# Query, key and value projections in half-batch units with split fp32r products

## The edit

A unit of work is now half a batch (512 tokens, all 256 features of queries or of keys). The weights and the turned rows are each split into a high and a low fp32r part, and every fp32 product becomes three fp32r products: high by high, low weight by high row, high weight by low row. The squared parts are the stationary operand of the norm matmuls, so that norms come out with tokens on partitions, and one maximum per half of the batches is taken over them. The inverse root of the variance is computed by GpSimd with a power, and ScalarE writes the normalised rows to a tile of their own. Four halves of x (with the expert rows in layer 1) can be in flight instead of two batches. The constant rows of the attention's query and key tiles are written by DMA instead of GpSimd memsets, the values' memset covers only the columns that stay one, and the first query and key loads of attention are issued after the fifth half instead of at the end. In layer 1 the values are copied by ScalarE. The storing tiles hold one half for queries and one for keys. The diff is cut to its core, and most removed lines are left out.

```diff
...
+    HALVES, T, W, X = 2 * B, BT // 2, S // 2, 4
+    PRODUCTS = ((0, 0), (1, 0), (0, 1))
...
+    def prepare(self, sb, raw, weights, biases, parts, x_dram, combine=None):
+        layer, T, W = self.layer, self.T, self.W
         n = f"L{layer}_"
...
+        self.weights, self.biases, self.raw = weights, biases, raw
+        self.parts = parts.rearrange("o i b (c p) t -> o i b p c t", p=P)
+        self.w = sb(n + "w", [P, 3, 2, DC, D])
+        if biases is not None:
...
+        self.stats, self.mv = sb(n + "stats", [P, T, 6]), sb(n + "mv", [P, 2, T, 2])
+        self.root, self.offset = sb(n + "root", [P, 2, T]), sb(n + "offset", [P, 2, T])
+        self.power = sb(n + "power", [P, T])
+        self.src = x_dram.rearrange("(n t p) d -> n p t d", p=P, t=T)
         if layer:
             x2_dram, self.pi, y_dram, self.rows = combine
...
+    def sync(self, e, qk):
+        for n in range(self.X):
+            self.fetch(e, n)
+            if n == 0:
...
+            self.keep_x2(e, 1)
+        for n in range(self.HALVES):
+            for op in range(2):
                 for i, made in enumerate((self.s.high, self.s.low)):
...
+    def fetch(self, e, n):
+        s, use = n % self.X, n // self.X
+        if use:
+            e.wait_ge(self.s.normed, self.T * (self.half(n) - self.X + 1))
+        if use and self.layer:
+            e.wait_ge(self.s.x2_out[s], DMA * use)
+        if self.layer:
             for k in range(2):
...
+    def keep_x2(self, e, n):
+        e.wait_ge(self.s.combined, n + 1)
+        e.dma_start(self.x2_dst[n, :, :, :], self.x[:, n % self.X, :, :]).then_inc(self.s.x2_out[n % self.X], DMA)
...
+        self.turn_pe(e, 0)
+        for n in range(self.HALVES):
+            self.qk_pe(e, n, 0)
+            if n:
+                self.norm_pe(e, n - 1, 1)
+            self.qk_pe(e, n, 1)
...
+    def turn_pe(self, e, n):
+        ps = self.m.wide(self.ring.slot(("turn", n)))
+        self.ring.wait_empty(e, ("turn", n))
+        for t in range(self.T):
+            e.wait_ge(self.s.normed, self.T * self.half(n) + t + 1)
+            for c in range(DC):
+                tr = e.transpose(ps[:, c * self.W + t * P:c * self.W + (t + 1) * P],
+                                 self.xn[:, n % 2, t, c * P:(c + 1) * P], self.m.ident[:, :])
+        tr.then_inc(self.s.turned, 1)
+    def qk_pe(self, e, n, op):
+        job = ("qk", n, op)
+        ps = self.m.wide(self.ring.slot(job))
+        self.ring.wait_empty(e, job)
+        e.wait_ge(self.s.w_low, 3 * self.layer + op + 1)
+        e.wait_ge(self.s.x_low, self.half(n) + 1)
+        last = (DC - 1, self.PRODUCTS[-1])
+        for c in range(DC):
+            for k in range(DC):
+                for i, j in self.PRODUCTS:
+                    mm = e.matmul(ps[:, c * self.W:(c + 1) * self.W],
+                                  self.w[:, op, i, k, c * P:(c + 1) * P].bitcast(FP32R),
+                                  self.xT[:, n % 2, j, k, :].bitcast(FP32R), start=(k, i, j) == (0, 0, 0),
+                                  stop=(k, (i, j)) == last)
+        mm.then_inc(self.s.qk_full, 1)
+    def v_pe(self, e, n):
+        ps = self.m.wide(self.ring.slot(("v", n)))
+        self.ring.wait_empty(e, ("v", n))
+        e.wait_ge(self.s.w_low, 3 * self.layer + 3)
+        last = (DC - 1, self.PRODUCTS[-1])
+        for t in range(self.T):
+            for k in range(DC):
+                for i, j in self.PRODUCTS:
+                    mm = e.matmul(ps[:, t * D:(t + 1) * D], self.xT[:, n % 2, j, k, t * P:(t + 1) * P].bitcast(FP32R),
+                                  self.w[:, 2, i, k, :].bitcast(FP32R), start=(k, i, j) == (0, 0, 0),
+                                  stop=(k, (i, j)) == last)
+            if t + 1 == self.T:
                 mm.then_inc(self.s.v_full, 1)
...
+    def norm_pe(self, e, n, op):
+        e.wait_ge(self.s.squared, self.unit(n, op) + 1)
+        for t in range(self.T):
+            for c in range(DC):
+                heads = slice(c * P // HD, (c + 1) * P // HD)
+                mm = e.matmul(self.norms[:, n * self.T + t, op, heads], self.square[:, op, c, t * P:(t + 1) * P],
+                              self.m.head_ones[:, :], start=True, stop=True)
         mm.then_inc(self.s.norm_full, 1)
...
         for i in range(3):
...
+            e.dma_start(self.raw[:, i, :, :],
                         self.weights[i].rearrange("(c p) n -> p c n", p=P)).then_inc(self.s.w_in, DMA)
         if self.biases is not None:
             for i in range(2):
                 e.dma_start(self.b_qk[:, i, :], self.biases[i]).then_inc(self.s.w_in, DMA)
             e.dma_start(self.b_v[:, :], across(self.biases[2], P)).then_inc(self.s.w_in, DMA)
...
+        self.wait_weights(e)
+        for i in range(3):
+            e.activation(self.w[:, i, 0, :, :].bitcast(FP32R), self.raw[:, i, :, :],
+                         ACT.Copy).then_inc(self.s.w_high, 1)
+        self.rows_act(e, 0)
...
+    def rows_act(self, e, n):
+        s = n % 2
+        e.wait_ge(self.s.rooted, self.half(n) + 1)
+        if n >= 2:
+            e.wait_ge(self.s.turned, self.half(n) - 1)
+        for t in range(self.T):
+            e.activation(self.xn[:, s, t, :], self.x[:, n % self.X, t, :], ACT.Identity,
+                         scale=self.root[:, s, t:t + 1], bias=self.offset[:, s, t:t + 1]).then_inc(self.s.normed, 1)
+    def turn_act(self, e, n):
+        ps = self.m.wide(self.ring.slot(("turn", n)))
+        e.wait_ge(self.s.turned, self.half(n) + 1)
+        if n >= 2:
+            e.wait_ge(self.s.v_full, self.half(n) - 1)
+        e.activation(self.xT[:, n % 2, 0, :, :].bitcast(FP32R), self.chunks(ps), ACT.Copy).then_inc(self.s.x_high, 1)
...
+    def high_act(self, e, n, op):
+        ps, high = self.chunks(self.m.wide(self.ring.slot(("qk", n, op)))), self.split[0][:, op, :, :]
+        e.wait_ge(self.s.qk_full, self.unit(n, op) + 1)
+        if n:
+            e.wait_ge(self.s.part_out[op], PARTS * DMA * self.half(n))
         if self.biases is None:
...
+            moved = e.activation(high.bitcast(FP32R), ps, ACT.Copy)
         else:
...
+    def square_act(self, e, n, op):
+        e.wait_ge(self.s.high, self.unit(n, op) + 1)
+        if n:
+            e.wait_ge(self.s.norm_full, self.unit(n - 1, op) + 1)
+        e.activation(self.square[:, op, :, :], self.split[0][:, op, :, :], ACT.Square).then_inc(self.s.squared, 1)
...
+    def v_act(self, e, n):
+        ps = self.m.wide(self.ring.slot(("v", n)))
+        e.wait_ge(self.s.v_full, self.half(n) + 1)
+        e.activation(self.v_of(n)[:, :, :, 0:HD], ps.rearrange("p (t h w) -> p t h w", h=H, w=HD),
+                     ACT.Copy).then_inc(self.s.v_out, 1)
...
+        pieces = chain(*(self.normalise(e, n) for n in range(self.HALVES)))
+        def prepare(k):
+            for _ in range(k):
+                next(pieces, None)
+        prepare(3)
+        for i in range(3):
+            e.wait_ge(self.s.w_high, 3 * self.layer + i + 1)
+            e.tensor_tensor(self.w[:, i, 1, :, :].bitcast(FP32R), self.raw[:, i, :, :], self.w[:, i, 0, :, :],
+                            ALU.subtract).then_inc(self.s.w_low, 1)
+        prepare(1)
+        self.turn_dve(e, 0)
+        prepare(2)
+        for n in range(self.HALVES):
+            prepare(1 if n else 0)
+            self.low_dve(e, n, 0)
+            prepare(1)
+            self.low_dve(e, n, 1)
+            if n + 1 < self.HALVES:
+                self.turn_dve(e, n + 1)
+            prepare(1 if n else 2)
+            if not self.layer:
+                self.v_dve(e, n)
+            if n == self.HALVES // 2 + 1:
+                self.norm_max(e, 0)
...
+                    e.wait_ge(steps.sem, a)
+                for i in range(self.T):
+                    t = n * self.T + i
+                    added = e.scalar_tensor_tensor(out=x[:, i, :], in0=self.rows[k][:, n % self.X, i, :],
                                                    scalar=self.pi[:, t, k:k + 1], in1=x[:, i, :],
                                                    op0=ALU.mult, op1=ALU.add)
...
                 if k:
                     added.then_inc(self.s.combined, 1)
...
+                    e.wait_ge(self.s.combined, n + 1)
+                else:
+                    a = steps.of(added)
             yield
...
+        mv = self.mv[:, n % 2, :, :]
+        if n >= 2:
+            e.wait_ge(self.s.rooted, self.half(n) - 1)
+        if n:
+            e.wait_ge(self.s.moments, self.half(n))
+        for i in range(self.T):
+            a = steps.of(e.bn_stats(self.stats[:, i, :], x[:, i, :]))
+        for i in range(self.T):
+            e.wait_ge(steps.sem, a - self.T + 1 + i)
+            aggregated = e.bn_aggr(mv[:, i, :], self.stats[:, i, :])
+            if i + 1 == self.T:
+                aggregated.then_inc(self.s.moments, 1)
+            else:
+                steps.of(aggregated)
         yield
...
+    def turn_dve(self, e, n):
```

(129 more changed lines are left out.)

316 lines of the change are left out of this document (104 added, 212 removed).

## The computation

```python
def _layernorm(x, axis=-1, eps=1e-05):
    m = jnp.mean(x, axis=axis, keepdims=True)
    v = jnp.var(x, axis=axis, keepdims=True)
    return (x - m) / jnp.sqrt(v + eps)

# block 0: attention of layernorm(x), 16 heads of 16
Q = circulant(x, wq_c, wq_b)
K = circulant(x, wk_c, wk_b)
V = circulant(x, wv_c, wv_b)
attn_logits = jnp.einsum('bqhd,bkhd->bhqk', Q, K) * scale
attn_weights = jax.nn.softmax(attn_logits, axis=-1)

# block 1: x is first the sum of the block before: x + pi-weighted outputs of two experts
proj = x @ w_in
k, v, q = jnp.split(proj, 3, axis=-1)
scores = jnp.einsum('bhqd,bhkd->bhqk', q, k) * scale
scores = scores + _tisa_bias(amplitudes, sharpness, offsets, s)[None]
weights = jax.nn.softmax(scores, axis=-1)
```

## The kernel as it stood

| what | value |
|---|---|
| device time, median of 3 | 2369.72 us |
| profiled execution, its own time / its span | 2374.94 us / 2373.2 us |
| busy over the span: PE, DVE, ACT, POOL | 87%, 50%, 58%, 29% |
| from 50 to 125 us (layer 0 projection), PE busy | 70.06 of 75 us |
| from 1540 to 1568 us (start of layer 1 projection), PE busy; DMA | 0.04 of 28 us; share 0.69, 243 GB/s |
| from 1600 to 1640 us, PE busy; DVE busy; DMA | 29.36 of 40 us; 26.36 us; share 0.96, 324 GB/s |
| from 1640 to 1690 us, PE busy; DVE busy; DMA | 44.88 of 50 us; 34.36 us; share 0.54, 208 GB/s |

### One profiled run, no edit

One profiled execution on the slowest core, in us unless ns is written; L12 is line 12 of the kernel. 1 busy time (PEld: TensorE's weight loads), 2 busy tenths in 40 slices (PEclk: granted clock), 3 DMA queues, 4 the chain that ended last, 5 costly groups with the idle time before them and its releaser, 6 DMA issues. The chain is left out here.

```text
span 2373.2 us, 37221 instructions
## 1 busy us (share of the span) xinstructions
PE 2070.4 (87%) x12235; PEld 1150.3 (48%) x12235; DVE 1176.8 (50%) x1880; ACT 1377.5 (58%) x1550; POOL 682.1 (29%) x499
## 2 busy tenths in 40 slices
PE   5989999999974579999999999858688888888897
PEld 2433333433333268888888888724322222222255
DVE  5630120302126833333333333266698898989856
ACT  2459879798863222333233323223399999999944
POOL 3000000000001042433334334130065665666622
PEclk9989999999995589999999999979899999999999
DMA  4464433543400141202221122068625344354021
GB/s 139 160 131 54 72 71 53 100 54 80 72 19 19 58 163 56 81 22 85 86 76 56 58 83 81 28 241 291 154 38 110 54 57 97 48 134 54 1 81 62
DMA packets 78241, 200.57 MB, mean 85 GB/s; under 512 B 12404, under 2 KB 43382, under 8 KB 74808
## 3 DMA queue, kind: packets, MB, share of 16 engines
q1 hardware_dynamic: 68472, 177.26, 30.4%
q0 software_dynamic: 6816, 18.62, 2.4%
q10 hardware_dynamic: 2752, 2.11, 0.3%
HBM read 336.22 MB, written 59.90 MB: 167 GB/s over the span
## 5 line engine op out<-in xcount | busy, mean ns | idle before, releaser
L946 PE MATMUL psum<-A_qa,A_ka 64*128 64x512 f32 x2048 | 416.2, 471 | 84.9 <-ACT A1f_probs L992 52.3
L946 PEld LDWEIGHTS psum<-A_qa,A_ka 64*128 64x128 f32 x2048 | 171.5, 188 | 540.4 <-ACT A1f_probs L992 272.6
L1084 POOL TENSOR_TENSOR A1f_probs<-A1f_probs,A1f_bias 128x512 f32<-128x512 f32 x256 | 329.6, 1288 | 355.9 <-ACT A1f_probs L992 355.8
L2020 PE MATMUL psum<-e_w_high,e_xT 128*128 x1136 | 385.4, 400 | 3.8 <-DVE e_xT L1970 3.8
L980 ACT ACTIVATE A0f_probs<-psum 128x1024 f32<-128x1024 f32 x256 | 298.9, 1168 | 69.6 <-PE psum L946 69.5
L1042 DVE SCALAR_TENSOR_TENSOR A1f_probs<-psum,A1f_bias 128x1024 f32<-128x1024 f32 x256 | 313.2, 1224 | 41.6 <-PE psum L946 27.1
L992 ACT ACTIVATE A0f_probs<-psum 128x1024 f32<-128x1024 f32 x256 | 301.5, 1178 | 0.0
L1977 DVE TENSOR_TENSOR e_hT<-psum,e_hT 128x1024 fp32r<-128x1024 f32 x71 | 86.9, 1225 | 419.9 <-ACT e_hT L1941 419.9
L984 ACT ACTIVATE A1f_probs<-A1f_probs 128x1024 f32<-128x1024 f32 x256 | 270.7, 1058 | 39.6 <-DVE A1f_probs L1042 39.4
L962 PE MATMUL psum<-A1f_probs,v 128*32 128x512 f32 x2048 | 276.1, 612 | 2.5 <-POOL A1f_probs L1084 1.6
L962 PE MATMUL psum<-A0f_probs,v 128*32 128x512 f32 x2048 | 277.8, 615 | 0.5 <-ACT A0f_probs L992 0.5
(11 more groups left out here) (283 smaller groups left out, 2613.9 us busy)
## 6 DMA issues: line engine op xcount, KB each, us to landing
e_w_raw<-in_experts SPq DMA_DIRECT2D x73, 3072.0 KB, 11.6
qk_parts<-L_part SPq DMA_DIRECT2D x64, 512.0 KB, 2.6
A_qa<-qk_parts SPq DMA_DIRECT2D x192, 128.0 KB, 4.6
A_ka<-qk_parts SPq DMA_DIRECT2D x192, 128.0 KB, 7.7
om<-results SPq DMA_DIRECT2D x8, 1024.0 KB, 7.7
A1f_bias<-tables SPq DMA_DIRECT2D x32, 256.0 KB, 11.4
A1f_bias<-tables SPq DMA_DIRECT2D x16, 448.0 KB, 11.7
L_x<-in_x SPq DMA_DIRECT2D x4, 1024.0 KB, 6.9
```

Source lines behind the costliest of these rows:

```text
L946: mm = e.matmul(ps[:, side * HALF:(side + 1) * HALF], self.qk.ka[rows, s, pair, kt * P:(kt + 1) * P].bitcast(FP32R), self.qk.qa[rows, s, p ...
L1084: e.tensor_tensor(fourth, fourth, self.bias_of(*w[1:], slice(self.FOURTH, GH)).rearrange("p h q -> p (h q)"), ALU.mult).then_inc(self.mult ...
L2020: mm = e.matmul(out, left[part].bitcast(FP32R), moving.bitcast(FP32R), start=start and i == 0, stop=stop and i == 2)
```

## Forecast, written ahead of the run

The prediction took the projections to be bound by PE's products, with DMA limiting layer 1; 34 us from layer 0 plus 33 from layer 1 is 67, less some 5 for stalls: 2308 us, 8 times in 10 between 2286 and 2336.

## Timing with the edit

Run time went down by 1.5%.

| | before | after |
|---|---|---|
| device time, median (range) | 2371.01 us (2367.97 to 2375.07) | 2334.75 us (2332.7 to 2337.23) |
| ratio, 95% interval | | 0.9846 (0.9828 to 0.9865) |
| span of the profiled execution | 2373.2 us | 2333.4 us |
| layer 0: first product | 31.57 us | 22.75 us |
| layer 0: first score | 151.98 us | 135.94 us |

The time to layer 0's first score, the two stretches between, and the time to the end add up to the span of a profile. Layer 0's projection gives 16.0 us and layer 1's 19.6 us, together 35.7 of the 39.8 us between the two profiled spans (the medians are 36.3 us apart); the rest of the program gives 0.65 us between the stages and 3.5 us behind the second.

A forecast was written before the change was run, and what follows sets the result against it.

The forecast's parts named there:

- a half batch takes 11.5 us of PE: Both projection stages: PE needs an estimated 11.5 us per half batch, 92 us per layer, turns and norms about unchanged.
- the fp32r products take 24 us off a layer: Both projection stages: products fall from 90.0 us in fp32 to 66 us in fp32r, 24 us less a layer.
- layer 0's first product at 15 to 17 us: Head of layer 0: first product at 15 to 17 us instead of 31.57, through half-size units and no memsets beside VectorE.
- Layer 1's head, forecast 11 us shorter: Start of layer 1's projection: the head shortens by about 11 us against a first product at 1572.82 us.
- the attention's first loads leave the tail: End of layer 1's projection: the attention's first loads no longer lie there; with a tail of 9 us, first score at 1675.
- 118 were forecast: Layer 0's first score near 118 us, 34 us earlier: 92 us of products and about 9 us of bound, meeting and shift rows.
- 5 us "for stalls": Whole kernel: some 5 us taken off the 67 us summed gain of the two layers, for stalls.
- 13 us a half in layer 1 for DMA: Layer 1's projection: DMA at share 0.96 and 324 GB/s makes a half about 13 us, not 11.5; 104 us from 1562.
- the rival that each half runs as one chain (2440 us): Both projections: turn, split, product, split, store run serially, some 21 us a half, each layer about 35 us longer; slower: chance 0.04.

## Looking back

### Why the prediction was right, and where it overshot

The forecast was 2308 us within 2286 to 2336, against 2334.75 measured: the direction is right, the size is 36 us where 62 were forecast, and the measured time lies only 1.25 us inside the upper end of the range.

**The main cause of the outcome.** Both projection stages are shorter, by 16.0 and 19.6 us, and no other stretch moved by more than 3.5 us. Some 17 of these 35.7 us are their heads: the first product comes 8.8 us earlier in layer 0 and 8.2 us earlier in layer 1, counted from the start of the stage. In layer 0 the head is shorter mainly because GpSimd's memsets no longer slow VectorE's normalisation: with this part of the change alone (the constant rows by DMA and a smaller memset of the values) the kernel before had its first product 7.0 us earlier. Layer 1's head kept its length in that kernel; no run took it apart. The other 19 us lie between the first product and the first score, because an undisturbed half of layer 0 (half a batch, the new unit of work) takes 11.26 us instead of 13.80 us. Of these 2.54 us, 1.90 are there with fp32 products too (11.90 us): per batch some 2 us are the turning of rows and its copy, which no longer stop PE, and 1.2 us are the norms, 0.21 us each instead of 0.52 us. Only 0.64 us a half are the fp32r products: with products in fp32 the changed kernel took 2337.13 us, 2.4 us more by the medians and 5.7 us by the ratios. Stalls hid a part of their worth: in a kernel that issues the attention's first loads in groups between the stores, fp32 products cost 12.6 us by the medians and 15.6 us by the ratios. Included in the outcome is that 13.8 us were given back by the attention's first loads in the middle of the stage: with these alone put back to its end the kernel took 2320.95 us.

**Step: "a half batch takes 11.5 us of PE".** Right in its sum, 11.26 us undisturbed, and with some luck in its parts. Of the 11.5 us, 66 / 8 = 8.25 us were products and 3.25 us the rest; measured from start to start they are 8.84 us and 2.42 us.

**Step: the fp32r products take 24 us off a layer.** The term was too large. It sets two measures against each other: 90.0 us is a busy time, in which the pipelined products are counted to their modelled ends, and the 66 us come from products that start 0.23 us apart. From start to start the products of an undisturbed batch before were 21.7 us, 87 us for four, and now 8.84 us a half, 71 us for eight (both estimates from single batches), so 16 us less a layer; the busy time fell from 90.0 to 75.2 us. In the new units the format alone makes a half's products 1.7 us shorter, 14 us a layer, and 1.1 of the 1.7 turn into waits for the low parts of the turned rows and for ScalarE's rows. The estimate of a half was right all the same, since the shorter norms and the hidden turns, which the prediction took as unchanged, made up for it.

**Step: layer 0's first product at 15 to 17 us.** It came at 22.75 us. The reasons for a shorter head were right: the kernel before with the constant rows by DMA and the smaller memset alone has its first product at 24.55 instead of 31.57 us, for VectorE's normalisation is no longer slowed. What was missed is that the DMA fill, issued behind the first fetch, delays the other fetches to 10.09 us, and that VectorE waits 7.66 us for the second half of x before it splits the first turned rows. With the fill behind all four fetches the first product came at 17.66 us and the kernel took 2322.18 us. Layer 1's head, forecast 11 us shorter, became 8.2 us shorter; with the fill behind the fetches it was 11.7.

**Step: "the attention's first loads leave the tail".** This step failed in its sign, and it is the largest error. The prediction counted the 24 loads as a gain, and gave DMA a limit in layer 1 alone. They occupy SyncE for 11.6 us and the queue for about 22 us at 123 to 151 GB/s, though the DMA share is near 1 throughout; the stores of the next half lie behind them, and since each part has one store tile, ScalarE and then PE stop: 17.8 us where ScalarE otherwise waits 3.9 us in layer 0, 12.3 us in layer 1. In four groups of six between the stores the same loads let the kernel take 2308.25 us. That this is the forecast number is partly chance: in that kernel the first product still came at 22.77 us, layer 0's first score at 122.11 us where 118 were forecast and layer 1's 139.0 us behind its first issue where 136 were, and the stretches outside the two stages, forecast unchanged, were 7.0 us shorter than before.

The Trainium skill, page SBUF — State Buffer, section "Door 1: The DMA port swizzle", says that DMA bandwidth depends on how many of 16 SBUF ports the partitions of a transfer reach, and its table gives partitions 0 to 15 four of them. By that rule the loads, into 16 partitions each, would be slow while the stores from 128 partitions are not. A quarter of the page's 436 GB/s would be 109 GB/s, an estimate; the trace shows 123 to 151 GB/s for the loads and over 400 for the stores, which agrees in kind and not in size. No run changed the number of partitions, so the rule itself was not tested here, and the loads also differ from the stores in their size (128 KB against 512 KB) and direction.

**Step: 5 us "for stalls", and 13 us a half in layer 1 for DMA.** Too small. From its first issue layer 1 took 149.83 us to the first score where some 136 were forecast. The DMA share was 0.91 over the stage, but at 284 GB/s, not the 324 that the prediction took from the best stretch before. ScalarE waited 35.1 us for stores; 20.0 of them were one wait, for a store issued right behind the bias tables of the attention. The kernel before also issued these tables among its stores and waited 12.9 us there. No run moved them, so what they cost was not measured.

**Step: the rival that each half runs as one chain (2440 us).** It did not happen: with the loads in groups, where stores landed in 4.0 us (median from 80 to 112 us), ScalarE waited for no store in layer 0. It is right in one thing, that the single tile makes a late store stop everything.

### What to carry to other kernels

A transfer that is moved "off the tail" must be placed by what is issued behind it: here loads into 16 partitions moved 123 to 151 GB/s while the DMA share read 1, and a store with one tile that lay behind a burst of them stopped ScalarE and PE. Feed such loads between the stores in small groups, and put filling transfers behind the fetches that the first product needs. Before counting on cheaper products, look at the PE timeline between them, and do not subtract starts from busy times: in an undisturbed half of layer 0 norms and turns were worth three times what the product's format was (1.90 against 0.64 us). And what the format gave in all depended on the stalls left: 2.4 us with the burst of loads, 12.6 us with the loads in groups.

### What was unexpected of the hardware

- With DMA busy in 9 tenths or more of nearly all slices, the rate was 123 to 151 GB/s during the loads into 16 partitions and 400 to 410 GB/s a few us later during the stores. The busy share alone does not tell how much is moved.
- VectorE's operation on 128x8 values at L199 took 2.93 us, that at L215 2.64 us, while GpSimd ran memsets; without them 0.17 us each. In layer 1 of the kernel before, operations of VectorE ran at their usual length beside the same memsets (L484: 16 in 6.62 us, which is 0.41 us each), so not every operation is held.
- The first products of a stage were slow though the granted clock reads 1.00 there: in layer 0 of the changed kernel the first 24 fp32r products took 7.21 us (22.75 to 29.96), where two later groups of 12 took 5.75 us together; in the kernel before, the first 8 fp32 products (16 entries of the timeline) took 9.16 us (31.57 to 40.73) and 8 later ones 7.04 (88.89 to 95.93). No run shows why.
- Behind the second stage, from layer 1's first score to the end, the six kernels with the new projection took 660.9 to 662.5 us and the two with the old one 664.7 and 665.4 us. The change was not aimed at this stretch, and no run took it apart.
